# One loop over both tiles' layer 0 experts, with the near tile's router inside the far tile's experts

**Profile.** The page is one execution under the profiler, slowest core; times in us unless marked ns, Lnnn a source line. Parts: engine busy times, 40 slices in busy tenths (PEclk is TensorE's granted clock), DMA queues, the critical chain, the costliest instruction groups (busy, mean ns, idle before and its releaser), DMA issues.

```text
span 169.0 us, 3793 instructions; the slowest of 8 cores (168.5 to 169.0 us)
## 1 busy us (share of the span) xinstructions
PE 160.8 (95%) x1334; PEld 130.5 (77%) x1334; DVE 124.0 (73%) x465; ACT 91.4 (54%) x244; POOL 58.1 (34%) x103
## 2 busy tenths in 40 slices
PE   6989999999899999999999999999999898999994
PEld 6757978688677865475578899978988786776993
DVE  5886674677967978974757996779568799835881
ACT  4545642355247641076556758459056764877581
POOL 7301696069901895012001000311316715301340
PEclk9999999999999999999999999999999999999999
DMA  4999994000000000000000000000000000000001
GB/s 80 226 300 276 254 340 173 4 2 0 0 0 6 0 4 0 0 0 4 0 0 0 6 0 0 19 0 17 0 0 4 0 2 0 4 0 4 0 4 31
DMA packets 3394, 7.43 MB, mean 44 GB/s; under 512 B 416, under 2 KB 2224, under 8 KB 3248
## 3 DMA queue, kind: packets, MB, share of 16 engines
q1 hardware_dynamic: 3056, 7.06, 14.4%
q10 hardware_dynamic: 320, 0.14, 0.3%
HBM read 6.93 MB, written 0.13 MB: 42 GB/s over the span
## 4 chain that ended last, share of the span: by engine, by line
PE 74%; DVE 12%; ACT 5%; POOL 4%; issue 3%; POOLq 1%; DVEq 0%; ACTq 0%
PE act_bank L409 39%; PE dve_bank L409 24%; PE act_bank L413 7%; PE dve_bank L413 3%; DVE CV L1889 2%; POOL lg L1446 2%; POOL rstd L1372 1%; DVE stats L1564 1%; DVE X L1659 1%; ACT QS L1044 1%; DVE mv L1569 1%; DVE XN L1585 1%; POOL pack_l L1425 1%; POOLq L132 1%; DVE QHX L1799 0%
## 5 line engine op out<-in xcount | busy, mean ns | idle before, releaser
L409 PE MATMUL act_bank<-ones_row 128*128 128x128 f32 x306 | 42.5, 288 | 1.4 <-POOL mv L1461 1.4
L1372 POOL TENSOR_TENSOR rstd<-mv,mhalf 128x1 f32<-128x1 f32 (+2 forms) x21 | 13.2, 630 | 80.0 <-DVE mv L1569 80.0
L409 PEld LDWEIGHTS act_bank<-ones_row 128*128 128x128 f32 x306 | 39.1, 201 | 1.8 <-POOL mv L1461 1.4
L409 PE MATMUL act_bank<-XT,pack_l 128*128 128x144 f32 (+4 forms) x92 | 19.1, 330 | 0.4 <-ACT XT L1044 0.4
L1129 ACT ACTIVATE probs_or_hidden<-act_bank 128x512 f32<-128x512 f32 (+4 forms) x36 | 15.0, 473 | 5.8 <-PE act_bank L409 5.7
L1068 ACT ACTIVATE probs_or_hidden<-act_bank 128x144 f32<-128x144 f32 (+1 forms) x32 | 10.4, 337 | 13.5 <-PE act_bank L409 13.1
L1793 DVE TENSOR_REDUCE QN<-dve_bank 128x3 f32<-128x462 f32 (+1 forms) x30 | 15.6, 573 | 1.3 <-PE dve_bank L409 1.1
L1659 DVE SCALAR_TENSOR_TENSOR X<-dve_bank,GATE,X 128x128 f32<-128x128 f32 x40 | 13.2, 346 | 3.5 <-PE dve_bank L409 2.6
L409 PEld LDWEIGHTS act_bank<-XT,pack_l 128*128 128x128 f32 (+1 forms) x92 | 13.2, 187 | 2.6 <-issue 0.8
L409 PE MATMUL dve_bank<-pack_l,probs_or_hidden 128*128 128x128 f32 (+1 forms) x128 | 14.6, 278 | 0.0
L409 PE MATMUL act_bank<-QS,KBM 128*128 128x128 f32 (+2 forms) x64 | 13.2, 313 | 0.4 <-ACT QS L1044 0.2
(11 more groups left out here) (306 smaller groups left out, 346.1 us busy)
## 6 DMA issues: line engine op xcount, KB each, us to landing
pack_l<-in_l SPq DMA_DIRECT2D x2, 768.0 KB, 10.3
pack_l2f<-in_l2f SPq DMA_DIRECT2D x1, 1024.0 KB, 17.8
pack_l<-in_l SPq DMA_DIRECT2D x1, 648.0 KB, 15.9
pack_l<-in_l SPq DMA_DIRECT2D x1, 640.0 KB, 18.8
pack_l<-in_l SPq DMA_DIRECT2D x1, 532.5 KB, 6.6
pack_l1f<-in_l1f SPq DMA_DIRECT2D x1, 512.0 KB, 12.7
rows<-in_rows SPq DMA_DIRECT2D x1, 460.0 KB, 13.6
pack_l<-in_l SPq DMA_DIRECT2D x1, 264.0 KB, 14.2
```

The source lines that it names most:

```text
L409: return pe.matmul(o, lhs, rhs, start=start, stop=stop, **k)
L1372: pool.tensor_tensor(rstd[:, n, 0:k], mv[:, n, 0:k, 1], mhalf[:, 0:k], ALU.pow).then_inc(norm_rstd, 1)
```

**Old kernel.**

| what | value |
|---|---|
| time, median of 3 runs | 170.95 us (170.65 to 172.37) |
| the profiled execution's own time | 170.78 us |
| its span in the profile, slowest core | 169.0 us |
| TensorE matmul busy | 160.8 us (95%) |
| VectorE busy | 124.0 us (73%) |
| ScalarE busy | 91.4 us (54%) |
| GpSimd busy | 58.1 us (34%) |
| chain that ended last, by engine | TensorE 74%, VectorE 12%, ScalarE 5%, GpSimd 4% |

**Reference program.**

```python
def _L0_ffn_ref(x, wg1, bg1, wg2, w_in, w_out):
    ...
    g = jax.nn.gelu(xt @ wg1 + bg1, approximate=False)
    logits = g @ wg2
    probs = jax.nn.softmax(logits, axis=-1)
    top_vals, top_idx = jax.lax.top_k(probs, K)          # K = 2 of E = 8
    gates = jnp.zeros_like(probs).at[jnp.arange(n)[:, None], top_idx].set(top_vals)
    h = jax.nn.gelu(jnp.einsum('nd,edh->enh', xt, w_in), approximate=False)
    o = jnp.einsum('enh,ehd->end', h, w_out)             # H = 256 hidden
    y = jnp.einsum('ne,end->nd', gates, o)
...
x = x + _L0_xattn_ref(_layernorm(x, axis=-1), ctx_1024)
x = x + _L0_ffn_ref(_layernorm(x, axis=-1), ...)
x = x + _L1_xattn_ref(_layernorm(x, axis=-1), ctx_1024, ctx_1024, mask_Bx1xSxS2_bk0, ...)
x = x + _L1_ffn_ref(_layernorm(x, axis=-1), ...)
...
```

**Modification.** The two expert loops become one over 16 steps. The near tile's transposes (far step 1), router (step 2) and logits (step 3) stand inside the far experts, and the near logits leave PSUM through ScalarE. The near tile's warming products are gone, and the halo's sum stands in the first near step. On GpSimd the near gates' power comes between the multiplication that makes KBN and the far tile's next norm power, and no longer behind that power. On VectorE the near norm ends before the far gates, the near gates start inside the far experts, and their first part stands between the two halves of the far tile's next norm. The masked queries move from near step 3 to step 2, ahead of `queries(FAR)`. Two TensorE sequences are put in another order: the second half of the first output product, and the key transposes, now all of KN and then all of KNL.

```diff
@@ -359,7 +359,7 @@
 
         def hidden_of(n, n_cols):
 
-            return HTF[:, n, :] if n < 2 * NE else HT[:, n % NHT, 0:n_cols]
+            return HTF[:, n, :] if n < 2 * NE else HT[:, (n - 2 * NE) % NHT, 0:n_cols]
 
         a_no, v_no = {}, {}
 
@@ -459,8 +459,9 @@
                 b = open_v("l0_out", s)
                 for i, k in enumerate(rows(s)):
                     o = b[0:k, i * D:(i + 1) * D]
-                    mm(o, tile(PNT[s], i, k), CN, stop=False)
-                    last = mm(o, tile(PNL[s], i, k), CL, start=False)
+                    sides = ((PNT, CN), (PNL, CL))
+                    for x, (p, v) in enumerate(sides[::-1] if i else sides):
+                        last = mm(o, tile(p[s], i, k), v, start=x == 0, stop=x == 1)
                 last.then_inc(dve_filled, 1)
 
 
@@ -499,36 +500,41 @@
                 b = open_v("wsum")
                 mm(b[:, 0:2], ones_row[:], wsum[:, 0:2]).then_inc(dve_filled, 1)
 
-            def l0_ffn(s, beside):
-                norm_t(1, s)
-                keep_warm(2)
+            def router(s):
                 wait_a("XT", 1, s)
-                wait_loaded(pe, "l0_0")
                 b = open_a("GT", s)
                 mm(b[0:32, 0:COLS[s]], w["wg1"], XT[s][:, 0:COLS[s]]).then_inc(act_filled, 1)
-                base = s * 2 * NE
-
-                def up(e):
+
+            def logits(s):
+                wait_a("GT", s)
+                b = (open_v if s == FAR else open_a)("l0_logits", s)
+                mm(b[:, 0:NE], GT[s][:, 0:P], w["wg2"])
+                mm(b[:, NE:2 * NE], GT[s][:, P:2 * P], w["wg2"]).then_inc(dve_filled if s == FAR else act_filled, 1)
+
+            def l0_ffn(beside):
+
+                def up(n):
+                    s, e = divmod(n, NE)
                     for i, (a, _) in enumerate(L0_CHUNKS):
-                        if s == 0 and e == a:
+                        if n == a:
                             wait_loaded(pe, f"l0_{i}")
                     for k in range(2):
-                        expert_up(base + 2 * e + k, s, w_in[e][:, k * P:(k + 1) * P])
-
+                        expert_up(2 * n + k, s, w_in[e][:, k * P:(k + 1) * P])
+
+                norm_t(1, FAR)
+                keep_warm(2)
+                wait_loaded(pe, "l0_0")
+                router(FAR)
                 up(0)
-                if s == NEAR:
-                    halo_sum()
-                wait_a("GT", s)
-                b = open_v("l0_logits", s)
-                mm(b[:, 0:NE], GT[s][:, 0:P], w["wg2"])
-                mm(b[:, NE:2 * NE], GT[s][:, P:2 * P], w["wg2"]).then_inc(dve_filled, 1)
-                for e in range(NE):
-                    if e + 1 < NE:
-                        up(e + 1)
-                    beside(e)
-                    expert_down(base + 2 * e, [w_out[e][:, k * D:(k + 1) * D] for k in range(2)], s)
-                    if s == FAR and e in (4, NE - 1):
-                        halo_down(e // J - (e == 4))
+                logits(FAR)
+                for n in range(2 * NE):
+                    s, e = divmod(n, NE)
+                    if n + 1 < 2 * NE:
+                        up(n + 1)
+                    beside(n)
+                    expert_down(2 * n, [w_out[e][:, k * D:(k + 1) * D] for k in range(2)], s)
+                    if n in (4, NE - 1):
+                        halo_down(n // J - (n == 4))
 
 
             def kv_products(a):
@@ -548,10 +554,10 @@
                 pe.wait_ge(kn_ready, a + 1)
                 for g0, g1 in ((0, 3), (3, G)):
                     b = open_a("KS", a, g0)
-                    for g in range(g0, g1):
-                        o = (g - g0) * C
-                        tr(b[:, o:o + P], KN[:, J * g:J * g + J, :].rearrange("p j w -> p (j w)"))
-                        last = tr(b[:, o + P:o + C], KNL[:, J * g:J * g + J, :].rearrange("p j w -> p (j w)"))
+                    for v, c0, c1 in ((KN, 0, P), (KNL, P, C)):
+                        for g in range(g0, g1):
+                            o = (g - g0) * C
+                            last = tr(b[:, o + c0:o + c1], v[:, J * g:J * g + J, :].rearrange("p j w -> p (j w)"))
                     last.then_inc(act_filled, 1)
 
             def queries_norm(a, s):
@@ -815,12 +821,19 @@
 
 
             def beside_l0_far(e):
+                if e == 1:
+                    norm_t(1, NEAR)
+                if e == 2:
+                    router(NEAR)
                 if e == 3:
+                    logits(NEAR)
                     k_transposes(0)
                 if e == 6:
                     kv_products(1)
 
             def beside_l0_near(e):
+                if e == 0:
+                    halo_sum()
                 if e == 1:
                     queries_norm(0, FAR)
                 if e == 2:
@@ -981,8 +994,7 @@
             keep_warm(4)
             l0_out(NEAR)
             pe.wait_ge(consts_bf, 1)
-            l0_ffn(FAR, beside_l0_far)
-            l0_ffn(NEAR, beside_l0_near)
+            l0_ffn(lambda n: beside_l0_far(n) if n < NE else beside_l0_near(n - NE))
             attention1()
             keep_warm(3)
             k_transposes(1)
@@ -1068,24 +1080,29 @@
                 ins = act.activation(o, i, ACT.Gelu) if bias is None else act.activation(o, i, ACT.Gelu, bias=bias)
                 ins.then_inc(act_free, 1)
 
-            def l0_ffn(s, beside):
-                norm_t(1, s)
+            def router(s):
                 b = bank("GT", s)
-                if s == 0:
-                    wait_loaded(act, "l0_0")
                 if s == NEAR:
                     act.activation(GT[s][:], b[0:32, 0:2 * P], ACT.Gelu, bias=w["bg1"]).then_inc(act_free, 1)
                 else:
                     act.activation(GT[s][:, 0:P], b[0:32, 0:P], ACT.Gelu, bias=w["bg1"])
                     halo = b[0:32, P:P + HR].rearrange("p (o t) -> p o t", o=1).broadcast_to([32, P // HR, HR])
                     act.activation(GT[s][:, P:2 * P].rearrange("p (o t) -> p o t", t=HR), halo, ACT.Gelu, bias=w["bg1"]).then_inc(act_free, 1)
+
+            def logits_near():
+                drain(("l0_logits", NEAR), lg[NEAR][:, 0].rearrange("p t e -> p (t e)"), first(2 * NE))
+
+            def l0_ffn(beside):
+                norm_t(1, FAR)
+                wait_loaded(act, "l0_0")
+                router(FAR)
                 for k in range(2):
-                    hidden(s * 2 * NE + k, COLS[s])
-                for e in range(NE):
-                    if e + 1 < NE:
+                    hidden(k, COLS[FAR])
+                for n in range(2 * NE):
+                    if n + 1 < 2 * NE:
                         for k in range(2):
-                            hidden(s * 2 * NE + 2 * (e + 1) + k, COLS[s])
-                    beside(e)
+                            hidden(2 * (n + 1) + k, COLS[(n + 1) // NE])
+                    beside(n)
 
             def weight_sums(k):
 
@@ -1314,7 +1331,12 @@
                 l3_relu(1)
 
             def beside_l0_far(e):
+                if e == 1:
+                    norm_t(1, NEAR)
+                if e == 2:
+                    router(NEAR)
                 if e == 3:
+                    logits_near()
                     k_transposes(0)
 
             def beside_l0_near(e):
@@ -1486,8 +1507,8 @@
             gate_exps(FAR)
             masks()
             keys_natural(0)
+            gate_exps(NEAR)
             power()
-            gate_exps(NEAR)
             keys_grouped(0)
             wait_loaded(pool, "rows")
             add_bias(FAR, w["bp1"], 2)
@@ -1633,18 +1654,32 @@
                 link(red(M[:, 7, :], L[:, k], AX, ALU.max))
                 link(tt(L[:, k], L[:, k], over(M[:, 7, :], NE), ALU.is_equal))
 
-            def l0_gates(s, beside):
+            def l0_gates_start(s):
                 L, M = lg[s], gm[s]
-                b = bank("l0_logits", s)
-                free(cp(L[:, 0], b[:, 0:2 * NE].rearrange("p (t e) -> p t e", e=NE)))
-                freed()
+                if s == FAR:
+                    b = bank("l0_logits", s)
+                    free(cp(L[:, 0], b[:, 0:2 * NE].rearrange("p (t e) -> p t e", e=NE)))
+                    freed()
+                else:
+                    dve.wait_ge(act_free, a_no["l0_logits", s] + 1)
                 link(red(M[:, 0, :], L[:, 0], AX, ALU.max))
                 tt(L[:, 5], L[:, 0], over(M[:, 0, :], NE), ALU.subtract).then_inc(l0_shifted, 1)
-                beside()
-                first_best(L, M, 0, 1)
+
+            def l0_gates_first(s):
+                first_best(lg[s], gm[s], 0, 1)
+
+            def l0_gates_mid(s):
+                l0_gates_first(s)
+                l0_gates_second(s)
+
+            def l0_gates_second(s):
+                L, M = lg[s], gm[s]
                 link(stt(L[:, 2], L[:, 1], -3.0e38, L[:, 0], ALU.mult, ALU.add))
                 first_best(L, M, 2, 3)
                 link(tt(L[:, 3], L[:, 3], L[:, 1], ALU.add))
+
+            def l0_gates_end(s):
```

(19 more changed lines are left out.)

**After the run.** The edit cost 0.92% of the run time.

| what | before | after |
|---|---|---|
| time, median | 170.95 us | 172.5 us (22 runs, lowest 172.26) |
| ratio to before, 95% interval | | 1.0092 [1.0069, 1.0116] |
| span in the profile, slowest core | 169.0 us | 170.5 us |
| TensorE matmul busy | 160.8 us | 159.8 us |
| VectorE busy | 124.0 us | 129.9 us |

The kernel became slower by 0.9%. TensorE's busy time shrank by 1.0 us, and VectorE is busy for 5.9 us more with one instruction fewer. Some executions of nearly every kernel here are longer by 1.5 us or more, because some of their cores are, and a median can fall among them.

What follows compares the result with a forecast made beforehand. The prediction took TensorE to bound this stretch, except for a chain of waits in the near expert loop. Gains of 0.7 + 0.2 and some 0.3 us made 1.2 us, giving 169.8 us, range 168.5 to 171.2 us.

Steps and rivals of the forecast that it cites:

- the price of the near gates in their new place: VectorE, ahead of the far query norm: five near gate steps were counted at about 0.2 us each.
- The near gates were to come about 2 us earlier: VectorE: with the near power run before the far second layer norm needs GpSimd, gates come about 2 us earlier.
- The wait of 0.7 us for the masked queries: TensorE before the halo scores: masked queries would be ready in time, gaining 0.7 us.
- the near gates' late power: GpSimd, near expert loop: power starting at 36.10 us and taking 2.91 us was said to make VectorE's masked queries late.
- the far query transposes near 36.2 us: TensorE, after the halo sum: would reach these transposes near 36.2 us, as before, and idle there.
- the 0.6 us of warming products: TensorE, near tile: dropping two warming products, four matmuls of 0.61 us, would mostly not be gained.
- The grouped key transposes and the turned order of the first output product: TensorE: these two reorderings may give 0.2 us.
- The strongest way to a slower kernel: Far query norm 1.5 to 2 us later, TensorE idling longer than it waited for masked queries: 171.9 us.
- near products ahead of the far experts: TensorE, far expert loop: near products, four matmuls of 1.13 us plus transposes and router, make far expert work end later.
- forecast gain of 1.2 us: Whole kernel: 0.7 us, 0.2 us and some 0.3 us of the rest, expected to reach the end.

**Why the prediction was wrong.**

The main cause of the slower kernel is a collision of VectorE with GpSimd. The change put the start of the near gates on VectorE beside GpSimd's undivided multiplication of 4.31 us, and a subtraction of 16 columns took 3.98 us where it had taken 0.17 us. VectorE couldn't free its banks, and TensorE stood still for 1.15 us. With that start moved four expert steps later, and nothing else changed, the kernel took 171.1 us against 172.5 us, level with the kernel before (ratio 0.9997 [0.9965, 1.0029]). With the multiplication cut in four and the start left in its place, the subtraction took 1.06 us and the kernel 171.2 us.

The step of the prediction that failed is the price of the near gates in their new place. It counted gate steps at about 0.2 us each, and put the chance that GpSimd's multiplications hold them at nothing, without a reason.

Point by point:

- The forecast was 169.8 us, range 168.5 to 171.2 us, with a chance of 0.09 for slower by over 1%. Measured were 172.5 us, ratio 1.0092 [1.0069, 1.0116], 0.9% slower. The direction was wrong and the range missed.
- The near gates were to come about 2 us earlier. This is where the failed price shows. The near power did run early (28.26 us and not 36.10 us). But the gates were ready at 42.73 us, 2.38 us later than before (40.35 us). The price of 0.2 us came from a stretch where GpSimd worked at a power. In their new place the gate steps ran beside GpSimd's undivided multiplication, which held one for 3.98 us, and its grouped key multiplications, beside which they took up to 1.08 us. With those steps clear of all long multiplications the gates were ready at 38.01 us, 2.34 us earlier than before: the size was right for an undisturbed VectorE.
- The wait of 0.7 us for the masked queries was to be gained. The wait went, as forecast, but the halo's scores started 1.32 us later than before, since TensorE had lost more ahead of them. The reading of its cause was also off. The prediction laid the wait on the near gates' late power. In the kernel before, with the power left where it was and only the grouped multiplications moved away, the wait went too: the two last gate steps took 0.15 and 0.17 us instead of 0.65 and 0.28 us, the masked queries 0.52 us instead of 0.78 us, and the kernel 169.97 us.
- TensorE was to come to the far query transposes near 36.2 us, as before, and to idle there, so that the 0.6 us of warming products would mostly not be gained. Measured were 38.06 us. Of the loss 1.29 us go with the held subtraction (36.77 us with it cleared) and 0.71 us with the last step of the far norm, which took 1.30 us beside a grouped multiplication and 0.59 us without. With both cleared the transposes started at 36.06 us, behind a wait of 0.73 us. So this step was right for an undisturbed VectorE.
- The grouped key transposes and the turned order of the first output product were to give 0.2 us. This term was too small. From the first key transpose to the next expert product TensorE took 2.08 us before and 1.63 us after, and from the first output product to the next transposes 1.66 us and 1.38 us, 0.73 us less in all. No run tried these two alone.
- The strongest way to a slower kernel was named as the far query norm coming 1.5 to 2 us later than before. The transposes behind it came 1.88 us later, TensorE idled 1.44 us there, and the 171.9 us named for it were nearest to the result. The reason that the prediction offered for such a delay, near products ahead of the far experts, wasn't the one: without held steps and with the same order they came no later than before. The symptom was foreseen, and the mechanism wasn't.
- What the change was worth beside the collisions: with every long multiplication out of the way the kernel with the change took 169.78 us (ratio 0.9917 [0.9873, 0.9962]), and the kernel without it 169.97 us (0.9936 [0.9884, 0.9988]) once its grouped multiplications were moved in the same way. The first is the forecast 169.8 us almost exactly, but by luck, since about 1.0 us of the forecast gain of 1.2 us could be had without the change. The two intervals overlap. The six shortest executions, 169.56 to 169.81 us and 169.86 to 170.00 us, speak for a gain of about 0.2 us, and the two new orders of TensorE's work are in it. What the merged loop gives by itself stays open.

The trace of before held a warning: VectorE's product of two 16-column tiles took 0.65 us at 39.39 us beside a grouped multiplication, and its like in the far gates 0.42 us beside the masks' first step. Both were there to be read ahead of the result.

**What to carry to other kernels.**

When a change moves a VectorE step, look at which GpSimd instruction runs at its new time. A small VectorE step with two SBUF inputs, in the middle of a chain that TensorE depends on, can take as long as that instruction: here 3.98 us for 0.17 us of work. Take durations for a sum from a stretch where the other engine does the same kind of work. When a long GpSimd instruction must stay, cut it (four parts cost 0.42 us in all) or put it where VectorE only reads PSUM or reduces, and then look through the whole new stretch for the next step that it catches: moving the grouped multiplications alone, to 43.6 us and later, held another step for 3.06 us and gave 174.09 us.

**What the runs showed of the hardware.**

- A VectorE step with two inputs in SBUF didn't slow down in proportion beside a GpSimd multiplication; it ended when that instruction ended (28.17 and 28.15 us). The Trainium skill, "SBUF — State Buffer", section "Who interferes with whom", says that such a step contends with a GpSimd instruction that reads SBUF and that the later one is blocked entirely. This case agrees: 3.98 us beside one of 4.31 us, 1.06 us beside four of 1.18 us.
- The norm's last step, a `tensor_scalar` with one tensor input in SBUF, was held too: 1.30 us for a pair that takes 0.59 us. Its first part, 128 rows of 128 columns, took 0.98 us and ended 0.09 us behind GpSimd's multiplication. The same section of the Trainium skill counts `tensor_scalar` among the operations that can contend for the shared ports, in VectorE's two-port modes, which agrees.
- VectorE's reductions of SBUF tiles stayed at 0.17 us beside these multiplications. Its updates of X from PSUM kept their time as well: in the kernel before, four of them took 1.25 us beside the grouped multiplications, as they did with these out of the way.
- Not every long GpSimd instruction holds VectorE. The power over 16 columns ran from 18.87 to 21.77 us in the changed kernel, and eleven VectorE steps within it, two-input ones among them, took 0.17 to 0.21 us. By the Trainium skill's rule in that section, a hold for the whole instruction, the two-input ones would have been blocked; here the page and the measurement differ, and the measurement decides.
- A held step can stay held over several GpSimd instructions in a row. With the grouped multiplications moved and the gates started late, halo_spread waited from 44.34 to 47.41 us, over three multiplications of 1.03 us and the short ones between them. Why a step got in behind one multiplication at the other places, and not here, was not tried.
- TensorE's clock could fall behind a wait. With only the grouped multiplications moved, TensorE was busy up to a wait of 1.67 to 1.69 us on all eight cores of the profiled execution; on three of them the granted clock then stood at 0.5, the level of 1.2 GHz, for about 3 us, and on five it stayed at 2.4 GHz. In the two kernels with this wait the mean granted clock was 0.99 or less on 8 of 32 and 8 of 80 cores, counted over all executions, and in the changed kernel and the other variants on 5 of 488. What decides it on a core was not tried.
